# A gated scan mixer and a routed expert layer: the last batch reordered, its predecessor's rows added by DMA, and loads held back

## The edit

Six things change.

- In the last batch the eight additions of the previous batch's rows (`finish_previous`) leave VectorE. Two DMAs that GpSimd issues add `late_rows` into `resid` instead, and SyncE stores the result when both have landed.
- VectorE's order in the last batch is another: multiplies, scans and weighings of neighbouring pieces are interleaved, and some stand behind the statistics, ahead of what needs the roots.
- The high part of the hidden values is copied by ScalarE in the last batch, in two halves, and no longer by VectorE.
- Several steps of the last batch stand at other bank numbers on ScalarE and TensorE.
- In all batches but the last SyncE waits, ahead of the loads of the mixing weights 1 to 3, until planes 5 to 7 of the running batch have been turned, which TensorE does in the next batch; the store of rows and the next load of `x` stand behind these loads in the queue. In the first batch two other entries are moved ahead of them.
- On GpSimd the roots of y and a stand elsewhere in the last batch.

```diff
@@ -231,6 +231,7 @@
         y_scaled = sem("y_scaled")
         y_normed = sem("y_normed")
         out_ready, out_stored = sem("out_ready"), sem("out_stored")
+        rows_go, rows_added = sem("rows_go"), sem("rows_added")
 
         MIX_LINKS, ROUTE_LINKS, STAT_LINKS, OUT_LINKS = 8, 6, 3, 1
 
@@ -434,15 +435,17 @@
                 save_comb(nx)
                 for m in range(M):
                     sp.wait_ge(weighed, PLANES * bt.n + KT * (m + 1))
+                    if m == 1:
+                        sp.wait_ge(plane_turned, len(TURNED) * (bt.n + 1))
                     load_comb(nx, m)
 
             def run_first(bt, nx):
                 move_x(nx)
                 sp.wait_ge(experts_ready, 4)
                 save_up_bias()
+                load_resid(bt)
+                place_up_bias()
                 load_weights(bt, nx)
-                place_up_bias()
-                load_resid(bt)
 
             def run(bt, nx, pv):
                 load_next_x(bt, nx)
@@ -452,13 +455,17 @@
                 load_weights(bt, nx)
                 store(pv)
 
+            def store_added(pv):
+                sp.wait_ge(rows_added, 16 * C)
+                sp.dma_start(out_t[pv.n], t_rows(pv)).then_inc(out_stored, 16)
+
             def last(bt, pv):
+                load_expert(pv)
                 load_resid(bt)
-                load_expert(pv)
+                store_added(pv)
                 load_expert(bt)
-                store(pv)
                 for part in range(2 * C):
-                    sp.wait_ge(out_ready, C * bt.n + part + 1)
+                    sp.wait_ge(out_ready, C * pv.n + part + 1)
                     s = slice(part * T // (2 * C), (part + 1) * T // (2 * C))
                     sp.dma_start(out_t[bt.n, :, s], t_rows(bt)[:, s]).then_inc(out_stored, 16)
                 sp.wait_ge(out_stored, 16 * (B + 2 * C) + 1)
@@ -515,6 +522,13 @@
                 pool.dma_start(hid[:, p + KT, tokens(c)], hid[:, p, tokens(c)], accum_op=ALU.add
                                ).then_inc(plane_added[p], 16)
 
+            def add_rows(pv, c):
+
+                pool.wait_ge(y_normed, T * pv.n + (c + 1) * T // C + 1)
+                pool.sem_inc(rows_go, 1)
+                pool.dma_start(t_rows(pv)[:, span(c)], late_rows[:, span(c)], accum_op=ALU.add
+                               ).then_inc(rows_added, 16)
+
             def bn_power():
                 pool.wait_ge(bn_root_in, 1)
                 pool.tensor_tensor(small[:, 1], small[:, 0], neg_half[:, 0:KT], ALU.pow).then_inc(bn_root, 1)
@@ -545,12 +559,14 @@
                 add_plane(bt, 0, 0)
                 add_plane(bt, 1, 0)
                 add_plane(bt, 2, 0)
+                power("y", y_root_in, y_root, pv)
                 add_plane(bt, 3, 0)
                 add_plane(bt, 4, 0)
-                power("y", y_root_in, y_root, pv)
+                power("a", a_root_in, a_root, bt, 0)
+                add_rows(pv, 0)
+                add_rows(pv, 1)
                 add_plane(bt, 0, 1)
                 add_plane(bt, 1, 1)
-                power("a", a_root_in, a_root, bt, 0)
                 power("t", t_root_in, t_root, bt, 0)
                 power("a", a_root_in, a_root, bt, 1)
                 power("t", t_root_in, t_root, bt, 1)
@@ -652,6 +668,7 @@
                 act.activation(up_in1[0:H, chunk(c)], h32[0:H, chunk(c)], ACT.Relu).then_inc(hh_ready, 1)
 
             def copy_high_h(pv, c):
+                act.wait_ge(h_ready, done(pv, c))
                 act.activation(up_in2[0:H, chunk(c)], h32[0:H, chunk(c)], ACT.Relu).then_inc(hh_copied, 1)
 
             def high_h(pv, c):
@@ -695,11 +712,23 @@
                     act.activation(rows[:, t], ps_tok[:, t], ACT.Identity, bias=shift["y"][:, t:t + 1],
                                    scale=root["y"][:, t:t + 1]).then_inc(y_normed, 1)
 
...
+            def scale_previous_rows(pv, ts):
+                act.wait_ge(y_scaled, pv.n + 1)
+                scale_rows(pv, ts, late_rows)
+
             def normalise_first_t(bt):
                 act.wait_ge(t_scaled, done(bt, 0))
                 normalise("t", t_rows(bt), tiles(0), u_first_ready, 1)
 
             def scale_late_rows(bt, c):
+                if c == 0:
+                    act.wait_ge(rows_added, 16 * C)
                 act.wait_ge(y_scaled, B + c)
                 scale_rows(bt, tiles(c), late_rows)
 
...
             def last(bt, pv):
                 for i, bank in enumerate(banks(bt)):
-                    if i == 13:
+                    if i == 14:
                         normalise_t(pv, tiles(0))
                         normalise_t(pv, tiles(1))
                     if i == 16:
                         high_u(pv, 0)
                         high_u(pv, 1)
-                    if i == 18:
+                    if i == 19:
                         router_sigmoids(pv)
                     if i == 22:
                         hidden_part(pv, 0)
                     if i == 24:
+                        copy_high_h(pv, 0)
+                        high_h(pv, 0)
+                    if i == 25:
                         hidden_part(pv, 1)
-                    if i == 25:
-                        high_h(pv, 0)
                     if i == 28:
+                        copy_high_h(pv, 1)
+                    if i == 29:
                         high_h(pv, 1)
                     if i == 38:
-                        act.wait_ge(y_scaled, pv.n + 1)
-                        scale_rows(pv, (0, 1), late_rows)
+                        scale_previous_rows(pv, (0, 1))
+                        scale_previous_rows(pv, (2, 3))
+                        scale_previous_rows(pv, (4, 5))
                     if i == 39:
-                        scale_rows(pv, (2, 3), late_rows)
-                    if i == 40:
-                        scale_rows(pv, (4, 5), late_rows)
-                    if i == 41:
-                        scale_rows(pv, (6, 7), late_rows)
-                    if i == 47:
+                        scale_previous_rows(pv, (6, 7))
+                    if i == 45:
                         normalise_first_t(bt)
                     evacuate(bt, i, bank, False)
                 high_u(bt, 0)
@@ -1056,14 +1082,6 @@
                 dve.wait_ge(y_normed, T * (pv.n + 1) + 1)
                 rows = t_rows(pv)
                 dve.tensor_tensor(rows, normed[:], rows, ALU.add).then_inc(out_ready, C)
-
-            def finish_previous(pv, ts):
-                rows = t_rows(pv)
-                for t in ts:
-                    dve.wait_ge(y_normed, T * pv.n + t + 2)
-                    ins = dve.tensor_tensor(rows[:, t], late_rows[:, t], rows[:, t], ALU.add)
-                if ts[-1] == T - 1:
-                    ins.then_inc(out_ready, C)
 
             def finish_late(b, c):
 
@@ -1257,73 +1275,71 @@
                 weigh(bt, pcs[7])
 
             def last(bt, pv):
-                pcs = pieces(bt)
                 a_moments(pv)
                 residual(pv)
                 t_moments(pv)
+                pcs = pieces(bt)
                 multiply(bt, pcs[0])
                 scan(bt, pcs[0])
                 scale_t(pv)
+                multiply(bt, pcs[1])
                 weigh(bt, pcs[0])
-                multiply(bt, pcs[1])
+                multiply(bt, pcs[2])
                 scan(bt, pcs[1])
                 weigh(bt, pcs[1])
-                multiply(bt, pcs[2])
                 scan(bt, pcs[2])
                 weigh(bt, pcs[2])
                 multiply(bt, pcs[3])
                 scan(bt, pcs[3])
                 weigh(bt, pcs[3])
                 route_logits(pv)
+                multiply(bt, pcs[4])
+                route_pick(pv)
+                multiply(bt, pcs[5])
                 low_u(pv)
-                multiply(bt, pcs[4])
                 scan(bt, pcs[4])
-                route_pick(pv)
                 weigh(bt, pcs[4])
+                scan(bt, pcs[5])
                 join_h(pv, 0)
-                multiply(bt, pcs[5])
-                scan(bt, pcs[5])
                 weigh(bt, pcs[5])
-                join_h(pv, 1)
                 multiply(bt, pcs[6])
                 scan(bt, pcs[6])
+                join_h(pv, 1)
                 weigh(bt, pcs[6])
-                low_h(pv)
                 multiply(bt, pcs[7])
+                low_h_late(pv, 0)
+                low_h_late(pv, 1)
                 scan(bt, pcs[7])
                 weigh(bt, pcs[7])
                 y_moments(pv)
                 multiply(bt, pcs[8])
                 scan(bt, pcs[8])
+                multiply(bt, pcs[9])
+                scale_y(pv)
                 weigh(bt, pcs[8])
-                scale_y(pv)
-                multiply(bt, pcs[9])
                 scan(bt, pcs[9])
                 weigh(bt, pcs[9])
                 multiply(bt, pcs[10])
+                multiply(bt, pcs[11])
                 scan(bt, pcs[10])
+                scan(bt, pcs[11])
                 weigh(bt, pcs[10])
-                multiply(bt, pcs[11])
```

(50 more changed lines are left out.)

## The program it belongs to

```python
# x is (8, 1024, 256), float32
def attn(x):                                  # M = 4 mixers, TOPK = 2
    top_vals, top_idx = top_k(einsum('bsd,dm->bsm', x, gate_W), 2)
    weights = softmax(top_vals)
    g = einsum('bsd,mde->mbse', x, Wg) + bg
    v = einsum('bsd,mde->mbse', x, Wv) + bv
    d = einsum('bsd,mde->mbse', x, Wd) + bd
    a = 0.001 + 0.998 * sigmoid(d)
    h = linear_scan(sigmoid(g) * tanh(v), a)  # h_t = a_t * h_{t-1} + x_t along the tokens
    comb = sum(one_hot(top_idx, M) * weights[..., None], axis=-2)
    return einsum('bsm,mbsd->bsd', comb, h)

def ffn(x):                                   # E = 8 experts, H = 64
    z = layernorm(x) * ln_g + ln_b
    z_bn = batchnorm(mean(z, axis=1))         # one vector for each batch
    probs = softmax(z_bn @ Wr + br)
    idx, gate = argmax(probs), max(probs)
    h = relu(z @ W_down[idx] + b_down[idx])
    return (h @ W_up[idx] + b_up[idx]) * gate

x = x + layernorm(attn(layernorm(x)))
x = x + layernorm(ffn(layernorm(x)))
```

## Baseline

| | before |
|---|---|
| median of 3 runs | 657.56 us (656.62 to 660.63) |
| the profiled execution's own time | 658.82 us |
| its span in the profile | 657.0 us |
| TensorE matmul busy | 615.0 us (94%) |
| VectorE busy | 579.6 us (88%) |
| ScalarE busy | 460.5 us (70%) |
| GpSimd busy | 107.4 us (16%) |
| moved by DMA | 77.10 MB, mean 117 GB/s |

### Profiler output for the unedited kernel

The page is one execution under the profiler, slowest core; times in us unless marked ns, Lnnn a source line. Parts: engine busy times, 40 slices in busy tenths (PEclk is TensorE's granted clock), DMA queues, the critical chain, the costliest instruction groups (busy, mean ns, idle before and its releaser), DMA issues. The chain is left out here.

```text
span 657.0 us, 9444 instructions
## 1 busy us (share of the span) xinstructions
PE 615.0 (94%) x3310; PEld 313.1 (48%) x3310; DVE 579.6 (88%) x1092; ACT 460.5 (70%) x791; POOL 107.4 (16%) x111
## 2 busy tenths in 40 slices
PE   8999999999989999899989999899989998999673
PEld 5444454554544554454544554454544544554431
DVE  6898979998899989998899989998899988779866
ACT  4668656978589666978589666977589667667314
POOL 2110122011120203111120203112110202112011
PEclk9999999899999999999999999999999999999687
DMA  8932672293705663283805653283705744221003
GB/s 219 232 130 51 118 226 90 44 194 66 257 0 115 155 170 120 45 192 67 256 0 113 157 160 129 45 190 68 257 0 102 168 128 162 47 46 34 0 26 116
DMA packets 76216, 77.10 MB, mean 117 GB/s; under 512 B 36692, under 2 KB 66696, under 8 KB 76168
## 3 DMA queue, kind: packets, MB, share of 16 engines
q1 hardware_dynamic: 70120, 56.31, 30.0%
q0 software_dynamic: 6048, 20.19, 16.2%
HBM read 38.85 MB, written 8.53 MB: 72 GB/s over the span
## 5 line engine op out<-in xcount | busy, mean ns | idle before, releaser
L1407 PE MATMUL ps_main<-xh,w_hi 128*128 128x512 f16 x768 | 291.7, 380 | 0.9 <-issue 0.7
L1407 PE MATMUL ps_main<-xl,w_hi 128*128 128x512 f16 x768 | 291.6, 380 | 0.0
L1407 PE MATMUL ps_main<-xh,w_lo 128*128 128x512 f16 x768 | 291.6, 380 | 0.0
L949 DVE TENSOR_TENSOR_SCAN hid<-decay_s,hid 128x1024 f32<-128x1024 f32 (+1 forms) x64 | 138.0, 2158 | 6.6 <-DVE hid L968 0.5
L613 ACT ACTIVATE hid<-ps_main,vecs 128x512 f32<-128x512 f32 x128 | 88.7, 693 | 76.4 <-PE ps_main L1407 76.1
L1407 PEld LDWEIGHTS ps_main<-xh,w_hi 128*128 128x128 f16 x768 | 75.8, 99 | 90.9 <-ACT gate_s L613 3.1
L1407 PEld LDWEIGHTS ps_main<-xl,w_hi 128*128 128x128 f16 x768 | 75.3, 98 | 90.9 <-issue 0.6
L613 ACT ACTIVATE decay_s<-ps_main,vecs 128x512 f32<-128x512 f32 x128 | 88.6, 693 | 37.5 <-PE ps_main L1407 35.7
L1407 PEld LDWEIGHTS ps_main<-xh,w_lo 128*128 128x128 f16 x768 | 75.3, 98 | 82.7 <-issue 0.3
L613 ACT ACTIVATE gate_s<-ps_main,vecs 128x512 f32<-128x512 f32 x128 | 88.7, 693 | 29.9 <-PE ps_main L1407 28.9
L515 POOL DMA_DIRECT2D hid<-hid x42 | 37.4, 927 | 287.6 <-DVE hid L961 206.7
(11 more groups left out here) (156 smaller groups left out, 597.2 us busy)
## 6 DMA issues: line engine op xcount, KB each, us to landing
hid<-hid POOLq DMA_DIRECT2D x35, 512.0 KB, 4.9
comb_all<-comb_dram SPq DMA_DIRECT2D x32, 512.0 KB, 5.9
x_in<-in_L_attn_x SPq DMA_DIRECT2D x16, 512.0 KB, 10.3
resid<-in_L_attn_x SPq DMA_DIRECT2D x8, 1024.0 KB, 6.0
out<-resid SPq DMA_DIRECT2D x7, 1024.0 KB, 9.3
hid<-hid POOLq DMA_DIRECT2D x7, 256.0 KB, 3.3
expert<-experts SPq DMA_DIRECT2D x8, 192.5 KB, 3.9
w_stage<-in_L_attn_Wg SPq DMA_DIRECT2D x4, 256.0 KB, 4.1
```

The costliest lines, as they stand in the source:

```text
L949: dve.tensor_tensor_scan(states(pc), staged(decay_s, pc, pc.c), states(pc), start, ALU.mult, ALU.add).then_inc(scanned, 1)
L1407: ins = pe.matmul(ps_main[:, i % BANKS], w[:, 3 * m + kind, k, half * P:(half + 1) * P], v[:, bt.par, span(c), k], start=(n == 0), stop=(n ...
```

## Measured

New time over old: 0.9883, so faster.

The changed kernel takes 650.8 us (median of 4 runs, 650.23 to 651.40) against 657.84 us before (656.62 to 660.63): 7.0 us less. The ratio is 0.9883, its 95% interval 0.9855 to 0.9912. The profiled execution took 651.22 us, its span is 649.4 us.

What follows compares the result with a forecast made beforehand. TensorE was taken to bound the first seven batches, VectorE the last. 2.9 - 0.5 + 1.1 + 1 + 1.3 = 5.8 us, less about 0.8, gave 5 us saved: 652.5 us, 649 to 656.5 eight times in ten.

Steps and rivals of the forecast that it cites:

- The steady batches, counted as zero: Seven batches before the last: TensorE, busy 79.26 of 81 us, bounds them, so held loads and store give about zero.
- VectorE is the limit of the last batch up to its last weighing: Last batch: VectorE works with hardly a gap until 622.11 us, so time saved must leave VectorE before 622.
- The chain behind the last weighing: End of the program, after VectorE's last weighing: some 34 us in one chain that the change leaves alone.
- The 0.8 us that the sum took off for planes turned too late: Last batch: TensorE cannot deliver the turned planes as early, a loss of about 0.8 us.
- The additions, 2.9 us less 0.5 us idle: Last batch: additions moved to DMA take 2.9 us off VectorE; about 0.5 us stays idle at the root of a.
- The wait for the root of t, 1.1 us: Last batch, VectorE: a multiply and a scan moved ahead cover this 1.12 us wait, counted as 1.1 us saved.
- the short gaps, 1 us: Last batch, VectorE: interleaving neighbouring pieces should save some 1 us of short idle gaps.
- The up products one bank earlier, 1.3 us: Last batch: the 2.2 us wait for the up products shrinks by one bank's 1.3 us.
- The rival: Seven batches: held transfers bring rows late, VectorE waits over 1.5 us in each, 663 us; no chance of its own given.

## Afterwards

### Why the time fell by 7.0 us, and where the prediction missed

The forecast was 652.5 us, with 649 to 656.5 as its range; 650.8 us lies in it. It rated a time within 1% as the likeliest, with 0.71, and faster by over 1% at 0.24; the time fell by 1.2%. The direction was right, and so was the last batch as the place of the larger part, but the sum came out near in part by luck: a gain that was counted as zero made up for terms that were too large.

The cause is not one part. Of the 7.0 us, two entries of SyncE's queue that change their order in the first batch gave 1.7 us alone (656.14 us); four places moved by a bank in the last batch gave 2.1 us alone (655.73 us); the additions taken from VectorE to DMA gave 1.5 us alone (656.34 us); each of these is uncertain by about 1 us. Together the three gave 5.3 us by their ratio (0.9919) and 5.6 us by the medians. What remains to the changed kernel, 1.0 us by the spans and 2.2 us by the medians, was not tried part by part; the profiles show it behind the statistics of y, where VectorE's new order ends VectorE's last weighing 3.1 us earlier.

- **The steady batches, counted as zero: the step that failed.** The prediction looked at the held loads and the held store only. These are worth nothing up to the last batch, as forecast: a kernel without the hold reaches the last batch's root of a (a step on GpSimd, one for each norm and batch, that serves as a milestone) at 540.51 us, the changed one at 540.56. But it passed over the two entries that move in the first batch. Before, the rows for the first residual were the last in the queue, behind the mixing weights that wait for VectorE, and VectorE waited 0.9 us for them in the second batch. With the order alone the kernel was 1.84 us ahead at the second batch's root of y. About 1.0 us of this is the wait; the other 0.85 us is the clock, which in the profile of before was 0.50 behind a TensorE that stood idle for 2.1 us (1.2 us with the new order). That part is in part chance, as in two other profiles with the old order and idle times of 2.2 and 2.4 us the clock stayed at 1.00.
- **VectorE is the limit of the last batch up to its last weighing: right only from the statistics of y on, and only for the kernel before.** Ahead of these statistics TensorE sets the pace. VectorE waited 3.0 us there for the routing and 2.2 us for the up products, and in two profiles with the same code up to there the root of y came 48.9 us behind the root of a where the transposes of u (the normalised rows) ran at half clock, and 47.3 us where they did not: the 1.6 us that TensorE lost arrived in full. The rows that the prediction read begin only at the statistics.
- **The chain behind the last weighing was said to be left alone by the change: it was not.** VectorE ended 10.4 us earlier and the tail began only 7.7 us earlier, because ScalarE's normalisation, the routing and 24 transposes on TensorE now ended last. These ran 4.97 us at a granted clock of 0.50 to 0.64, behind a TensorE that had stood idle 2.69 and 2.39 us. The clock was low at this place before too (0.60 on average from 610 to 620 us), but there VectorE's last weighing ended last and hid it. With idle matmuls, whose result nothing uses, in these two waits the transposes took 2.8 us at full clock, VectorE waited 0.81 us instead of 3.50, and the kernel took 649.81 us. The 0.8 us that the sum took off for planes turned too late was too small: the wait for the planes of the second half grew by 2.75 us, from 0.75 to 3.50.
- **The additions, 2.9 us less 0.5 us idle: too large.** Alone they gave 1.5 us: the wait for the root of a that they had filled opened by 1.15 us, and VectorE then waited 0.4 us longer for TensorE ahead of the last statistics. In the changed kernel a weighing stands in the first of these waits and 0.93 us stay idle, not 0.5.
- **The wait for the root of t, 1.1 us, and the short gaps, 1 us: right on VectorE.** The first is gone from the profile. Between the statistics of y and those of a VectorE needed 14.7 us before (587.41 to 602.15) and 13.2 us after (581.44 to 594.61), of which 0.6 us is the weighing that moved behind.
- **The up products one bank earlier, 1.3 us: right with the places moved alone,** where VectorE's wait for them fell from 2.24 to 0.95 us; in the changed kernel it fell to 1.29 us. With it came a term that was not in the sum. The turning of the previous batch's planes moved by a bank, from where TensorE waited 1.48 us to where it waits 0.37 us. With these places moved alone, VectorE reached the statistics of y 2.5 us earlier in the batch.
- **The rival,** that the held transfers make VectorE wait and the time becomes 663 us, did not come: in the profile after no wait for a DMA appears in VectorE's rows from the second batch to the end, and the lead hardly shrinks on the way (1.93 us at the second batch's root of y, 1.81 at the last one's root of a).

In the profiles the last batch shrank by 5.8 us, against the 5 us forecast. Of this 1.6 us is the clock: in the profiled execution of before the 16 transposes of u ran 3.55 us instead of 1.97. That fall came and went with no change in the code ahead of it, so a profile of one execution overstates the difference there; 4.2 us are left without it.

On the clock the Trainium skill, in "TensorE: Matmul & The Clock Gate", section "What's actually happening", says that the throttled state is the default and that activity releases it, and that the activity is watched in a window that runs freely and does not start anew with the kernel, so that the moment of the change varies. The traces agree: behind an idle TensorE the granted clock was 0.50, with the idle time filled in the tail it was 1.00, and equal idle times of 2.2 us were followed by a fall in the kernel before and by none in the changed one.

### What to carry to other kernels

Read a queue in program order before calling a change in it free: an entry that waits holds all that stands behind it, and here moving two entries ahead of the waiting ones was worth as much as the additions taken off VectorE (1.7 and 1.5 us alone). When the engine that ends last is relieved, look at what the next one waits for and at which clock it will run; VectorE was done 10.4 us earlier and the tail began 7.7 us earlier, because TensorE came out of an idle stretch at half its clock, which had been hidden behind VectorE before. A step that waits at a fixed place in an engine's loop is cheap to move: one bank later, and the wait is filled with work that has to be done anyway.

### What the runs showed of the hardware that was not expected

- Idle times of 2.18 to 2.20 us ahead of the same 16 transposes were followed by 3.55 us at a granted clock of 0.50 (before) and by 1.97 us at 1.00 (after, and in the kernel before with only the additions taken to DMA). One profile cannot tell which of them a kernel has as a rule.
- Two of the profiled executions had a fall of the clock at the start, to 0.78 and 0.79 on average from 8 to 24 us and to 0.79 from 8 to 16 us, and were 3.1 and 0.9 us later at the first root of a. Both were of kernels into which idle matmuls had been put, all of them issued later; what causes it is open.
- The runs of the kernel before spread over 4.8 us (655.55 to 660.34 in 35), those of the changed kernel over 1.2 us in 4. The kernel before with three of the parts together (the two entries of SyncE's queue, the four places, the additions by DMA) gave two groups of three, 652.03 to 652.27 and 653.70 to 653.80 us. The clock while u is turned, worth 1.6 us in the profiles, would be of that size, but only one of these executions has a profile, and the mean granted clocks of the groups (0.981 to 0.985 and 0.982) do not tell them apart. What divides them is open.
